# One-hots of edges, denominators, means and a normalisation moved between engines in a graph layer on one core

**Profiler page.** One profiled execution on the slowest core, in us unless ns is written; L12 is line 12 of the kernel. 1 busy time (PEld: TensorE's weight loads), 2 busy tenths in 40 slices (PEclk: granted clock), 3 DMA queues, 4 the chain that ended last, 5 costly groups with the idle time before them and its releaser, 6 DMA issues.

```text
span 2444.8 us, 43895 instructions
## 1 busy us (share of the span) xinstructions
PE 2094.9 (86%) x12977; PEld 1395.4 (57%) x12978; DVE 1728.4 (71%) x3445; ACT 696.3 (28%) x1167; POOL 1476.3 (60%) x1470
## 2 busy tenths in 40 slices
PE   5988986898888788888788887888399999879999
PEld 2444543565655455555456555555266666557776
DVE  6888984888888687888688887787444444336666
ACT  3555760211122111112121111221134344323332
POOL 3665666777777777777777777774222223234442
PEclk8999998999989899999899999899599999989999
DMA  9646646777777777777877778876344454456776
GB/s 290 193 133 228 212 139 182 231 240 214 192 237 232 218 217 214 201 211 233 221 222 216 218 193 213 243 225 194 95 153 162 159 168 158 143 189 242 250 249 211
DMA packets 185852, 497.58 MB, mean 204 GB/s; under 512 B 45244, under 2 KB 58044, under 8 KB 183880
## 3 DMA queue, kind: packets, MB, share of 16 engines
q0 software_dynamic: 95984, 309.84, 44.6%
q1 hardware_dynamic: 66649, 135.52, 17.7%
q10 hardware_dynamic: 23167, 51.60, 5.4%
HBM read 373.97 MB, written 122.76 MB: 203 GB/s over the span
## 4 chain that ended last, share of the span: by engine, by line
PE 31%; DVE 30%; issue 14%; POOL 9%; DMA 8%; ACT 5%; DVEq 2%; SPq 1%; POOLq 0%; PEld 0%; ACTq 0%; PEldq 0%
PE bank L304 6%; DVE region L1758 6%; PE bank L305 5%; PE bank L306 5%; DMA region<-table,idx 3%; DMA slots<-tok,posi 3%; PE bank L1214 2%; DVE ohs L1606 2%; POOL Wff L598 2%; POOL region L591 2%; POOL region L540 2%; PE bank L1267 2%; PE bank L1269 2%; PE bank L1268 2%; DVE region L1405 2%
## 5 line engine op out<-in xcount | busy, mean ns | idle before, releaser
L647 POOL DMA_INDIRECT region<-table,idx x122 | 116.2, 952 | 301.0 <-PE bank L1214 264.6
L591 POOL DMA_INDIRECT region<-table,ebuf x225 | 229.1, 1018 | 79.3 <-issue 79.0
L598 POOL DMA_INDIRECT Wff<-table,ebuf x200 | 230.3, 1152 | 61.0 <-issue 61.0
L591 POOL DMA_INDIRECT Wff<-table,ebuf x225 | 221.3, 983 | 69.6 <-issue 69.6
L598 POOL DMA_INDIRECT region<-table,ebuf x200 | 223.9, 1120 | 61.0 <-issue 60.1
L304 PE MATMUL bank<-Wff,region 128*125 128x512 f16 (+1 forms) x636 | 244.8, 385 | 12.4 <-DVE region L1894 7.4
L305 PE MATMUL bank<-Wff,region 128*125 128x512 f16 (+1 forms) x636 | 244.7, 385 | 0.0
L306 PE MATMUL bank<-Wff,region 128*125 128x512 f16 (+1 forms) x636 | 244.1, 384 | 0.0
L304 PE MATMUL bank<-Wsn,region 128*125 128x512 f16 x400 | 176.0, 440 | 70.2 <-ACT region L825 67.8
L825 ACT ACTIVATE region<-bank,sv 128x500 f32<-128x500 f32 x50 | 33.7, 673 | 675.0 <-DVE region L1742 648.1
L1076 PE MATMUL bank<-region,ohs 128*125 128x512 f16 x850 | 195.7, 388 | 26.1 <-DMA region<-table,ebuf 26.1
(11 more groups left out here) (298 smaller groups left out, 5432.2 us busy)
## 6 DMA issues: line engine op xcount, KB each, us to landing
yd<-region ACTq DMA_DIRECT2D x59, 512.0 KB, 3.0
x2d<-region SPq DMA_DIRECT2D x25, 512.0 KB, 10.4
table<-region SPq DMA_DIRECT2D x25, 512.0 KB, 4.5
region<-x2d SPq DMA_DIRECT2D x25, 512.0 KB, 5.1
table<-region POOLq DMA_DIRECT2D x50, 250.0 KB, 3.4
xnt<-region POOLq DMA_DIRECT2D x25, 500.0 KB, 4.0
region<-xnt SPq DMA_DIRECT2D x25, 500.0 KB, 5.1
x2t<-region SPq DMA_DIRECT2D x25, 500.0 KB, 4.2
```

What stands on the lines that cost most here:

```text
L591: pool.indirect_dma_start(out=ring[j][:, s, :], out_offset=None, in_=table, in_offset=bass.IndirectOffsetOnAxis(ap=ebuf[j][:, 2 * s:2 * s ...
L598: pool.indirect_dma_start(out=ring[j][:, s, :], out_offset=None, in_=table, in_offset=bass.IndirectOffsetOnAxis(ap=ebuf[j][:, 2 * s:2 * s ...
L647: pool.indirect_dma_start(out=tg[:, c, :], out_offset=None, in_=table2, in_offset=bass.IndirectOffsetOnAxis(ap=idx[:, 2 * turn + c:2 * tur ...
```

**Timings so far.**

| | before |
|---|---|
| median of 3 runs | 2438.61 us (2436.04 to 2452.51) |
| profiled execution | 2446.38 us, span 2444.8 us, mean granted clock 0.938 |
| TensorE / VectorE / ScalarE / GpSimd busy | 2094.9 (86%) / 1728.4 (71%) / 696.3 (28%) / 1476.3 us (60%) |
| chain that ended last | PE 31%, DVE 30%, issue 14%, POOL 9%, DMA 8%, ACT 5% |
| gather of 128 rows on GpSimd, 700 to 1600 us | median 0.95 us, longest 2.89 us |
| second stage | about 400 to 1790 us of the span |

**Task.**

```python
deg = jnp.maximum(jax.ops.segment_sum(jnp.ones(dst.shape, jnp.float32), dst, num_segments=6250), 1.0)
xn = _layernorm(x, axis=-1)
# graph part
neigh_sum = jax.ops.segment_sum(x[edge_src], edge_dst, num_segments=n)
neigh_mean = neigh_sum / jnp.maximum(deg, 1.0)[:, None]
h = x @ W_self.T + neigh_mean @ W_neigh.T + bias      # then a layer norm with gamma and beta
# attention part, 8 heads of 64
q = _feature_map(q * SCALE); k = _feature_map(k)      # elu(t) + 1
k_cumsum = k.sum(axis=2)
context = jnp.einsum('bhnd,bhne->bhde', k, v)
out = jnp.einsum('bhnd,bhde->bhne', q, context)
denom = jnp.einsum('bhnd,bhd->bhn', q, k_cumsum)[..., None] + 1e-08
out = out / denom
# both are added to x; then
x = x + _L0_ffn_ref(_layernorm(x, axis=-1)[None], ...)   # 2 shared and 8 routed experts, top 2
```

**Patch.** ScalarE instead of VectorE makes the one-hots: for each of 17 slots |destination - column|, then one Relu of 1 - |...| over all slots. VectorE still adds them up for the degrees, in an order of its own (`halved`). The denominators are computed for 8 heads as 8 x 250 in place of 128 x 250 four times, inverted in that form on VectorE, and spread to the 128 rows by four fp32 matmuls; ScalarE's copies of the denominators fall away. ScalarE scales the means and applies the second normalisation. One-hots of a group's first tile are made one group ahead. Some VectorE steps are put in another order.

```diff
@@ ScalarE @@
+            def onehots(g, j):
...
+                with act.Fori(lo, hi) as r:
+                    act.wait_ge(pair("e_in")[j], (r + 1) * 16)
+                    act.wait_ge(pair("agg_ps")[j], r + 1)
+                    for s in range(SLOTS):
+                        act.activation(oh[j][:, s, :], iota_f[:], ACT.Abs, bias=ebuf[j][:, 2 * s + 1:2 * s + 2], scale=-1.0).then_inc(made_in, 1)
+                    act.wait_ge(made_in, (SLOTS + 1) * r + SLOTS)
+                    act.activation(oh[j], oh[j], ACT.Relu, bias=ones[:], scale=-1.0).then_inc(made_in, 1)
+
+            def means(g, j):
...
+                act.activation(mean[:, j, :], bank[6][0:T, :], ACT.Copy, scale=dg[:, j, 1:2]).then_inc(sem["mean_sb"], 1)
...
+            def normalised(i):
...
+                    act.activation(tn[:, j, :], x2[:, j, :], ACT.Identity, scale=rs[:, j, :], bias=nm[:, j, :]).then_inc(sem["tn_sb"], 1)
...
-            def group(i, prev):
+            def group(i, prev, nxt, later):
...
                 if prev is not None:
                     turned(prev)
-                for c in range(2):
-                    act.wait_ge(sem["den_ps"], 2 * i + c + 1)
-                    act.activation(qr[:, 2 * c:2 * c + 2, :], two(c), ACT.Identity, bias=tiny[:]).then_inc(sem["q_den"], 1)
+                if nxt is not None:
+                    onehots(nxt, 1)
+                    means(nxt, 0)
...
                 if prev is not None:
                     gate(prev)
+                if later is not None:
+                    onehots(later, 0)
+                if nxt is not None:
+                    means(nxt, 1)
+                normalised(i)
...
@@ TensorE, in group @@
-                        for c in range(2):
-                            pe.wait_ge(sem["q_phi"], 2 * i + c + 1)
-                            for k in range(2):
-                                last = wmm(two(c)[:, k, :], blk_k[:, 2 * c + k, :], qe[:, 2 * c + k, :], start=True, stop=True)
-                            last.then_inc(sem["den_ps"], 1)
+                        for k in range(KC):
+                            pe.wait_ge(sem["q_phi"], 2 * i + k // 2 + 1)
+                            last = wmm(bank[1][0:8, 0:GT], key_heads[:, k, :], qe[:, k, :], start=(k == 0), stop=(k == KC - 1))
+                        last.then_inc(sem["den_ps"], 1)
                         if nxt is not None:
                             aggregate(nxt, 0)
+                        pe.wait_ge(sem["q_rec"], 2 * i + 2)
+                        for c in range(2):
+                            for k in range(2):
+                                last = wmm(two(c)[:, k, :], head_rows[:, (2 * c + k) * 128:(2 * c + k + 1) * 128], den, start=True, stop=True)
+                            last.then_inc(sem["spread_ps"], 1)
...
@@ VectorE @@
-            def onehots(g, j):
...
+            def halved(g, j):
...
-                    tt(oh[j], iota_f[:, None, :].broadcast_to([128, SLOTS, T]),
-                       ebuf[j][:, 1:2 * SLOTS:2][:, :, None].broadcast_to([128, SLOTS, T]), ALU.is_equal).then_inc(made_in, 1)
-                    dve.wait_ge(made_in, 6 * r + 1)
...
-                        tt(halves, oh[j][:, 0:8, :], oh[j][:, 8:16, :], ALU.add).then_inc(made_in, 1)
+                        tt(halves, oh[j][:, 0:8, :], oh[j][:, 8:16, :], ALU.add).then_inc(done, 1)
...
@@ VectorE, in group @@
                 if nxt is not None:
-                    onehots(nxt, 0)
+                    halved(nxt, 0)
+                dve.wait_ge(sem["den_ps"], i + 1)
+                if past(i):
+                    dve.wait_ge(sem["spread_ps"], 2 * i)
+                ts(den, bank[1][0:8, 0:GT], 1e-8, None, ALU.add).then_inc(sem["q_rec"], 1)
...
+                dve.reciprocal(den, den).then_inc(sem["q_rec"], 1)
+                dve.wait_ge(sem["xg_in"], 32 * (i + 1))
+                tt(xg, xg, beta_bc[0:T, None, :].broadcast_to([T, G, D]), ALU.add).then_inc(sem["h_gam"], 1)
+                if nxt is not None:
+                    means(nxt, 0)
                 for c in range(2):
-                    cc = slice(2 * c, 2 * c + 2)
-                    dve.wait_ge(sem["q_den"], 2 * i + c + 1)
-                    dve.reciprocal(qr[:, cc, :], qr[:, cc, :]).then_inc(sem["q_rec"], 1)
-                    dve.wait_ge(sem["q_rec"], 2 * i + c + 1)
-                    for k in (2 * c, 2 * c + 1):
-                        stt(qe[:, k, :], qe[:, k, :], ksum[:, k:k + 1], qr[:, k, :], ALU.mult, ALU.mult).then_inc(sem["q_hat"], 1)
+                    dve.wait_ge(sem["spread_ps"], 2 * i + c + 1)
+                    for k in range(2):
+                        stt(qe[:, 2 * c + k, :], qe[:, 2 * c + k, :], ksum[:, 2 * c + k:2 * c + k + 1], two(c)[:, k, :], ALU.mult, ALU.mult).then_inc(sem["q_hat"], 1)
+                if prev is not None:
+                    gate(prev)
                 for c in range(2):
                     cc = slice(2 * c, 2 * c + 2)
                     dve.wait_ge(sem["q_hi"], 2 * i + c + 1)
                     tt(qh[:, 1, cc, :], qe[:, cc, :], qh[:, 0, cc, :], ALU.subtract).then_inc(sem["q_lo"], 1)
                 if nxt is not None:
-                    means(nxt, 0)
-                if prev is not None:
-                    gate(prev)
-                if nxt is not None:
-                    onehots(nxt, 1)
...
+                    halved(nxt, 1)
...
-                normal(i, x2, sem["x2_sb"], sem["z_step"], XS ** -2)
-                dve.wait_ge(sem["z_step"], NORM_STEPS * (i + 1))
-                for j in range(G):
-                    if past(i):
-                        dve.wait_ge(sem["tn_lo"], 2 * i)
-                    ts(tn[:, j, :], x2[:, j, :], mv[:, j, 0:1], rs[:, j, :], ALU.subtract, ALU.mult).then_inc(sem["tn_sb"], 1)
                 if nxt is not None:
                     means(nxt, 1)
+                normal(i, x2, sem["x2_sb"], sem["z_step"], XS ** -2, 1)
+                dve.wait_ge(sem["z_step"], NORM_STEPS * (i + 1) + i)
+                stt(nm[:], mv[:, :, 0:1], -1.0, rs[:], ALU.mult, ALU.mult).then_inc(sem["z_step"], 1)
```

More of the change, by code:

```diff
@@ L71, in gps_layer_kernel @@
             xn_hi xn_lo tab_out0 tab_out1 xt_ps xt_sb xt_out
-            k_ps k_neg k_exp k_relu kf k_hi k_lo ksum_add ctx_ps cx_sb cs_ps
+            k_ps k_neg k_exp k_relu kf k_hi k_lo ksum_add ctx_ps cx_sb
             ksum_ps m_ps ctx_sb ksum_sb beta_set mf_set mf_max mh_scale mh_hi mh_done
-            xt_in xg_in q_ps q_neg q_exp q_relu q_phi q_u den_ps q_den q_rec q_hat q_hi q_lo
-            e_in0 e_in1 gathered_a0 gathered_a1 gathered_b0 gathered_b1 onehot0 onehot1
+            xt_in xg_in q_ps q_neg q_exp q_relu q_phi q_u den_ps spread_ps q_rec q_hat q_hi q_lo
+            e_in0 e_in1 gathered_a0 gathered_a1 gathered_b0 gathered_b1 onehot0 onehot1 halved0 halved1
             deg_step ring_in0 ring_in1 agg_half0 agg_half1 agg_ps0 agg_ps1 agg_end mean_sb
@@ L134, in gps_layer_kernel @@
         dg = sb("dg", [T, 2, 2], F32)
+        nm = sb("nm", [T, 2, 1], F32)
         y0 = sb("y0", [T, 2], F32)
@@ L171, in gps_layer_kernel @@
         assert 2 * RING + SLOTS * T <= (OVER - 1) * FFB <= OVER * FFB - SLOTS // 2 * T
-        blk_k = over[:, (OVER - 1) * FFB:(OVER - 1) * FFB + 2 * KC * 128].bitcast(F32).rearrange("p (k n) -> p k n", k=KC)
-        assert 2 * RING + SLOTS * T <= (OVER - 1) * FFB and (OVER - 1) * FFB + 2 * KC * 128 <= OVER * FFB - SLOTS // 2 * T
+        tail = over[:, (OVER - 1) * FFB:(OVER - 1) * FFB + 2 * (KC * 8 + KC * 128 + GT)].bitcast(F32)
+        key_heads = tail[:, 0:KC * 8].rearrange("p (k h) -> p k h", k=KC)
+        head_rows = tail[0:8, KC * 8:KC * 8 + KC * 128]
+        den = tail[0:8, KC * 8 + KC * 128:KC * 8 + KC * 128 + GT]
+        assert 2 * RING + SLOTS * T <= (OVER - 1) * FFB and (OVER - 1) * FFB + 2 * (KC * 8 + KC * 128 + GT) <= OVER * FFB - SLOTS // 2 * T
         at = [0]
@@ L226, in gps_layer_kernel @@
         start_n = carve(region2, 1)
+        heads = carve(region2, KC * 8).rearrange("p (k h) -> p k h", k=KC)
         all_ones = tri[0:8, :]
@@ L445, in _ @@
                 if b == OVER - 1:
-                    sp.wait_ge(sem["den_ps"], 2 * NG)
+                    sp.wait_ge(sem["spread_ps"], 2 * NG)
                 part = slice(b * FFB, (b + 1) * FFB)
@@ L789, in _ @@
                 act.activation(Mf[:, b, :], bank[4 + b][:, :], ACT.Copy, scale=sv[:, S_CX:S_CX + 1]).then_inc(sem["cx_sb"], 1)
+            def onehots(g, j):
+                made_in = pair("onehot")[j]
+                act.wait_ge(sem["sched_set"], 1)
+                lo = act.value_load(rounds[0:1, j, bass.ds(g, 1)], min_val=0, max_val=4000)
+                hi = act.value_load(rounds[0:1, j, bass.ds(g + 1, 1)], min_val=1, max_val=4000)
+                moved = of(act, 5 + 2 * g + j)
+                act.wait_ge(sem["consts"], 1)
+                act.wait_ge(sem["iota_set"], moved)
+                with act.Fori(lo, hi) as r:
[6 more added lines that the diff above has]
```

(127 more changed lines are left out.)

**Outcome.** Faster: a run takes 1.1% less time than it did.

The kernel after takes 2412.0 us (median of 6, 2409.6 to 2424.0) beside 2441.9 us for the kernel before (median of 6): ratio 0.9886, interval 0.9855 to 0.9917. That is 30 us faster where 65 were forecast: on the edge of the range, and less than half of the size.

A forecast was written before the change was run, and what follows sets the result against it. GpSimd was taken to bound the second stage, the loop of TensorE and VectorE close behind. 2438.6 - 62 (holds by the compare) - 7 (last group) = 2370 us, put at 2374 us, range 2340 to 2412.

The forecast's parts named there:

- GpSimd sets the pace: Second stage: GpSimd, busy 234.75 of 300 us and never waiting for a ring, needs about 52 us a group.
- Without the compare 1.3 us less per tile, 62 us: GpSimd's gathers, second stage: some 1.3 us less per tile, 2.6 us a group, over 24 groups 62 us.
- The reading behind it: A gather meeting VectorE's one-hot compare of 2.37 us is held to the end of the 0.68 us add behind.
- that nothing else would hold gathers: Second stage: the sum 2438.6 - 62 - 7 = 2370 us included no new hold of GpSimd's gathers.
- The second loop follows: TensorE and VectorE, second stage: VectorE loses some 12 of 40 us a group; most of TensorE's 3.3 us wait goes.
- The last group: Last group of the second stage, bound by VectorE's chain: 5 to 8 us less, 7 in the sum.
- The strongest other side, ScalarE as the new limit: ScalarE's one-hots over 10 us a tile delay TensorE: 1.5 us more a group, 2475 us; slower given 0.08.
- TensorE's fourfold spread: TensorE, second stage: four short fp32 matmuls add 1.1 us a group.

**Why the prediction was wrong: one hold was taken away and another was made.**

The forecast was 2374 us, 2340 to 2412, from 2439 us; measured were 2412.0 us, beside 2441.9 us for the kernel before (ratio 0.9886, interval 0.9855 to 0.9917). The direction was right; the size was less than half.

**The main cause of the outcome.** In the second stage GpSimd issues gathers one after the other, 0.95 us each with 0.30 us between them, and its time is that of their number plus the time for which instructions of VectorE hold single ones beyond 0.95 us. The change took away the hold by the one-hot compare and, by a new order of VectorE's work, made a hold by the add of beta, which now stands right behind the compact reciprocal. The compare's hold of 72.7 us went away, the add's rose from 3.8 to 41.4 us, and all held time went from 105.9 to 64.1 us. The proof is two small edits of the kernel after. With the add at its old place it took 2389.0 us, and with the add left where it is but made to wait until the reciprocal is done, 2387.3 us.

**"GpSimd sets the pace": right.** With half of the matmuls of the sums left out, 35 us of TensorE's work in 300 us, the kernel took 2411.1 us (one run), as without that edit. With one of 17 gathers per tile left out it took 2368.9 us, 43 us less. And in each of eight kernels GpSimd's stretch is the sum of normal times, holds and waits within 1.3 us.

**"Without the compare 1.3 us less per tile, 62 us": the term was right, even small.** The compares of the kernel before held 72.7 us, 1.5 us a tile. With the compare alone put back on VectorE the kernel took 2489.2 us, 77 us more than the kernel after. The reading behind it was wrong in a detail that mattered. The gather was said to be held to the end of the add behind the compare. But its end lies 0.83 us after the end of the compare itself, and a gather beside the add of beta ends 0.82 us after that add. What holds is one instruction with two operands in SBUF, whatever it computes. In the kernel after, the gathers held by smaller adds and by fused steps (two operations in one instruction) also ended 0.81 to 0.86 us after the instruction; of 24 gathers issued during the fused steps of 0.48 us that have one operand in PSUM, none was held. Had this been read, the forecast would have asked where the change puts the other ones.

**The step that failed: that nothing else would hold gathers.** The sum left the remaining holds as they were. The forecast, the 62 us of the compare and 7 us of the last group taken from the time before, has no term for a new hold, and gives no reason for leaving it at nothing. The diff moves the add of beta from behind the one-hots to right behind the reciprocal, with no wait on VectorE's own work between them. In the kernel before the add hardly held anything: in 19 of 24 groups a gather or scatter had begun 0.01 to 0.04 us ahead of it, and in the other five it held a scatter, 3.8 us in all. The compare's hold ahead of it had set that rhythm, as the trace around 1030 us suggests: the add began 2.40 us after the compare's end, and the second gather behind the held one 2.38 us after it. Without the compare, at its old place, the add held 6.3 us. At the new place it holds one gather in every group, by 1.7 us (41.4 us in 24 groups). A wait in front of the add, and nothing else, brought 25 us.

**The second loop follows, with a gap that was overrated.** TensorE's wait behind VectorE fell only from 56.6 to 40.8 us (700 to 1600 us), and not by most of it, as forecast. TensorE's mean granted clock rose from 0.938 to 0.952. The wait did not cost time in the kernel after. But TensorE's loop is, by estimate, only some 1.5 to 2 us per group faster than GpSimd: of 61.3 us taken from GpSimd by one gather less per tile, 21 us came back as waits. So without the new hold the 2374 us of the forecast would not quite have been met either; 2387 us is what the two edits gave.

**The last group.** Forecast were 5 to 8 us less there. From the last sum over edges to the first gather of the experts it is 73.4 us where it was 79.4 us. But TensorE ends that sum 13.1 us behind the last gather, where it was 7.8 us, so the rest of the kernel after the last gather is as long as before (779.2 against 777.7 us). So this term of 7 us came to nothing. The beginning costs 4 us, which the forecast did not have: the first tile's one-hots are made in 7.1 us by ScalarE instead of 2.4 us by VectorE, the order for the second tile's edge list goes out 2.3 us later, and its gathers follow that order by 4.3 us in place of 2.5 us. Why the last step grew is open.

**The strongest other side, ScalarE as the new limit, did not come.** Its one-hots took 7.1 us a tile, not over 10, and ScalarE is busy 149 of 300 us. TensorE's fourfold spread costs 1.86 us a group, not the 1.1 of the forecast, and VectorE lost the work that it was to lose (183.85 of 300 us against 238.65). By itself all that made next to no difference: with compare and add put back, and the rest of the change left in, the kernel took 2433.6 us, ratio 0.9973 (0.9961 to 0.9984). No run moved the compare alone, so whether TensorE's loop would have kept up with the faster gathers without the lighter work of VectorE is open.

The Trainium skill, page "SBUF — State Buffer", section "Who interferes with whom", says that a VectorE instruction with two SBUF inputs contends with a GpSimd instruction that reads SBUF. The traces agree: compare and add of beta hold gathers, whose offsets lie in SBUF. The reciprocal, with one input, holds none: a gather issued during it took 0.95 us once the add behind it had been made to wait. The same section of the Trainium skill says that the order of issue decides who blocks. The traces agree with that too, since with the waiting add a gather that begins 0.1 us ahead of it passes in 0.95 us.

**What to carry to other kernels.**

When GpSimd issues indirect DMAs back to back, look at it first, even if its busy share is lower than that of others: busy time plus 0.30 us per instruction was the whole stretch here. Then the cost of a VectorE instruction is not its own time but how many gathers it holds, so list the instructions with two SBUF operands, before and after a change, with what they stand behind; one that stands ready behind a slow instruction holds for that one's time as well, and a wait between them can be free. A changed order is a change with a cost of its own, also when only work is taken away.

**What the runs showed of the hardware.**

- A gather of 128 rows takes 0.95 us of GpSimd. Issued while a VectorE instruction with two SBUF operands ran, it ended 0.82 us after that instruction (0.81 to 0.86), whichever it was: the compare of 2.37 us, the add of 1.15 us, fused steps of 0.75 us. A scatter ended 1.06 us after.
- An add behind a running reciprocal of 1.70 us held gathers that were issued up to 1.4 us ahead of the add's own start (the longest took 3.38 us). With an explicit wait on the reciprocal, gathers issued 0.78 us ahead of the add took 0.95 us. That the standing add itself keeps them out is the reading that fits both; the runs show no other view of it.
- Behind an instruction that already holds a gather, a second one does not add to the hold. Of two fused steps with SBUF operands that ran back to back, the first ended at 1075.24 us and the second at 1075.91; a gather begun during the first ended at 1076.10, 0.86 us after the first.
- A reciprocal of 8 rows by 250 columns took 1.70 us and one of 128 rows by 500 columns 3.27 us: with sixteen times the rows and twice the columns the time was 1.9 times as long, so it went with the columns.
- Short ScalarE instructions of 128 x 125 are listed at 386 ns each, yet 17 of them took 5.03 us, 0.30 us from one to the next.
